# A two-layer linear attention kernel: queries one product sooner and values one product later in each step

## The edit

The order of the products becomes q0, q1, v0, q2, v1, q3, v2, v3 after the four keys, in place of q0, v0, q1, v1, q2, v2, q3, v3. The bank of each follows from its place in the tuple. ScalarE takes `v_hi(1)` after `h_hi(1)`, VectorE takes `v_lo(1)` after `query_after(2)`, and the guard of the last unit's y blocks moves from block 1 to block 0. Nothing is added or removed; the list of the final step on ScalarE and VectorE stays as it was.

```diff
-MIXED = ("k0", "k1", "k2", "k3", "q0", "v0", "q1", "v1", "q2", "v2", "q3", "v3")
+MIXED = ("k0", "k1", "k2", "k3", "q0", "q1", "v0", "q2", "v1", "q3", "v2", "v3")
@@ ScalarE, step
                 if A:
                     k_hi(1)
                     query_exp(1)
-                    v_hi(1)
                     q_hi(0)
                 h_hi(1)
+                if A:
+                    v_hi(1)
                 tanh(3)
@@ VectorE, step
                 silu(1)
                 film_b(3)
                 if A:
-                    v_lo(1)
                     k_lo(0)
                     query_after(2)
+                    v_lo(1)
                 silu(2)
@@ TensorE, ys
                     if final(v):
-                        if t == 1:
+                        if t == 0:
                             pe.wait_ge(dve_q, 4 * v + 4)
@@ TensorE, step
                 if A:
                     for t in range(NT):
-                        values(t)
                         if t < 3:
                             queries(t + 1)
+                        values(t)
```

## The computation

```python
# layer 0: 16 heads of 32; layer 1: 8 heads of 64, same form; x is (16, 512, 512), float32
xn = layernorm(x)
q, k, v = xn @ Wq + bq, xn @ Wk + bk, xn @ Wv + bv     # 512 x 512 weights
k = where(mask, -inf, k); v = where(mask, 0, v)
q = softmax(q, within a head); k = softmax(k, over the 512 tokens)
attn = einsum('bhse,bhsd->bhed', k, v)
y = einsum('bhtd,bhed->bhte', q, attn)
scale, shift = split(silu(emb) @ film_emb_W + b)
h = layernorm(y) * (1 + scale) + shift
x = x + silu(h) @ film_out_W + b                       # then layer 1 on this x
```

## Baseline

| what | value |
|---|---|
| median time | 1628.39 us |
| profiled execution, its span | 1626.06 us, 1622.7 us |
| TensorE (PE) busy | 1571.9 us, 97% |
| VectorE (DVE) busy | 1347.7 us, 83% |
| ScalarE (ACT) busy | 818.4 us, 50% |
| GpSimd (POOL) busy | 1047.4 us, 65% |
| PE waits for a transposed key part before the attention product (L1606) | 6.4 us in 5 waits |
| PE busy from 1060 to 1110 us, inside the loop | 49.99 of 50.00 us |
| mean granted TensorE clock | 0.996 |

### One profiled run, no edit

One profiled execution on the slowest core, in us unless ns is written; L12 is line 12 of the kernel. 1 busy time (PEld: TensorE's weight loads), 2 busy tenths in 40 slices (PEclk: granted clock), 3 DMA queues, 4 the chain that ended last, 5 costly groups with the idle time before them and its releaser, 6 DMA issues.

```text
span 1622.7 us, 29080 instructions
## 1 busy us (share of the span) xinstructions
PE 1571.9 (97%) x9442; PEld 799.0 (49%) x9442; DVE 1347.7 (83%) x2588; ACT 818.4 (50%) x1460; POOL 1047.4 (65%) x1089
## 2 busy tenths in 40 slices
PE   7899999989999999999989999999999999999998
PEld 3445544544445544455544555555455555545554
DVE  6988887788887978988889888888888888888876
ACT  4665445434554435565545644445555544455532
POOL 3676665556665656767767766666766666667644
PEclk9999999999999999999999999999999999999999
DMA  9556876567855767666786666767666666666555
GB/s 293 113 113 152 205 165 148 131 166 172 167 127 137 159 127 158 132 146 144 156 174 128 147 156 150 161 147 164 136 148 149 155 160 150 148 151 143 122 110 143
DMA packets 598655, 245.66 MB, mean 151 GB/s; under 512 B 544822, under 2 KB 553030, under 8 KB 598556
## 3 DMA queue, kind: packets, MB, share of 16 engines
q1 hardware_dynamic: 591756, 234.98, 65.0%
q10 hardware_dynamic: 6800, 9.44, 1.9%
HBM read 76.44 MB, written 33.69 MB: 68 GB/s over the span
## 4 chain that ended last, share of the span: by engine, by line
PE 67%; DVE 15%; issue 5%; POOL 5%; SPq 4%; DMA 3%; ACT 1%; DVEq 0%; POOLq 0%; ACTq 0%
PE ps L1559 57%; PE ps L1606 4%; PE ps L1626 4%; DVE yh L1152 2%; SPq L309 2%; POOL xr L481 1%; DVE yh L1210 1%; SPq L299 1%; DVE qf L1183 1%; DVE ybs L1133 1%; POOL qf L481 1%; DVE Vs L1214 1%; DMA x_mid<-xr 1%; DVE rq L1188 1%; PE ps L1531 1%
## 5 line engine op out<-in xcount | busy, mean ns | idle before, releaser
L1559 PE MATMUL ps<-wsp,xT 128*128 128x512 f16 x3072 | 677.9, 380 | 16.2 <-DVE Vs L1214 12.4
L1559 PEld LDWEIGHTS ps<-wsp,xT 128*128 128x128 f16 x3072 | 296.5, 98 | 372.4 <-DVE Vs L1214 22.2
L1559 PE MATMUL ps<-xT,wsp 128*128 128x512 f16 x1536 | 355.5, 381 | 2.7 <-DMA xT<-khl 2.7
L1559 PE MATMUL ps<-wsp,hT 128*128 128x512 f16 x1536 | 337.6, 379 | 3.2 <-DMA hT<-hhl 3.0
L481 POOL TENSOR_TENSOR xr<-xin,bo 128x512 f32<-128x512 f32 x128 | 160.3, 1283 | 165.7 <-DMA x_mid<-xr 78.6
L705 ACT ACTIVATE kf<-kf,nkmax 128x512 f32<-128x512 f32 x128 | 91.8, 717 | 327.9 <-DVE nkmax L1128 327.8
L1559 PEld LDWEIGHTS ps<-wsp,hT 128*128 128x128 f16 x1536 | 149.8, 98 | 185.1 <-DMA hT<-hhl 4.5
L1559 PEld LDWEIGHTS ps<-xT,wsp 128*128 128x128 f16 x1536 | 147.1, 98 | 164.5 <-issue 7.9
L481 POOL TENSOR_TENSOR qf<-qf,rq 128x512 f32<-128x512 f32 x128 | 171.5, 1340 | 75.1 <-DVE rq L1198 75.1
L481 POOL TENSOR_TENSOR qhl<-qf,qhl 128x512 f16<-128x512 f32 x126 | 150.2, 1192 | 101.1 <-ACT qhl L765 101.1
L481 POOL TENSOR_TENSOR xh<-xh 128x512 f16<-128x512 f32 x126 | 154.3, 1225 | 84.2 <-ACT xh L697 84.1
(11 more groups left out here) (149 smaller groups left out, 2014.0 us busy)
## 6 DMA issues: line engine op xcount, KB each, us to landing
gb<-film_rows SPq DMA_DIRECT2D x32, 512.0 KB, 4.6
x_mid<-xr SPq DMA_DIRECT2D x64, 256.0 KB, 5.0
xin<-x_mid SPq DMA_DIRECT2D x16, 1024.0 KB, 5.5
out<-xr SPq DMA_DIRECT2D x64, 256.0 KB, 4.4
xin<-in_x SPq DMA_DIRECT2D x15, 1024.0 KB, 5.3
madd<-in_mask_BxS_ik SPq DMA_DIRECT2D x16, 256.0 KB, 3.8
wsp<-in_L_cond_W_emb ACTq DMA_DIRECT2D x4, 1024.0 KB, 6.1
madd<-in_mask_BxSx_fk SPq DMA_DIRECT2D x16, 256.0 KB, 3.4
```

The costliest lines, as they stand in the source:

```text
L1559: last = mm(ps[:, into, :], stationary(a, k), moving(b, k), start=(n == 0), stop=(n == 11))
```

## Expected

TensorE, busy 97% of the span, was taken to bound the kernel. From 1628.4 us, less 3 us for the early waits, plus 1.5 us for the final step, the forecast was 1627 us, with an 8 in 10 range of 1621 to 1632.

## On the chip

Slower: a run takes 0.78% more time than it did.

The kernel after took 1640.15 us (median of four runs, 1639.71 to 1640.68) against 1627.0 us before (four runs). The ratio is 1.0078, with a 95% interval of 1.006 to 1.0095: slower by about 13 us. The profiled execution has a span of 1638.2 us.

The account below looks back on a forecast made before the run.

Parts of the forecast that it names:

- TensorE sets the time, and only its idle time can be won: Whole kernel: TensorE is busy 97% of the span; the change alters only order, so it can win only TensorE's idle time.
- The wait for v_lo(0) goes away: Fourth product behind q0: its wait for v_lo(0), 11.5 us in nine waits before the loop, gives way to query_shift(1).
- The slots of v1 and v2 hang on query_shift(1) and query_shift(2): Where VectorE is behind: v1's slot opens 0.72 us sooner, then v2's wait gives back 0.3 to 0.4 us.
- The loop has nothing to win: Loop steps: only tenths of a wait for v_lo(0) per step, so no gain was counted there.
- The nine early waits bring 3 us: Before the loop: nine waits yield 0.35 to 0.7 us each, 3 to 6 us together; 3 us counted after give-back.
- The final step loses 1.5 us: Final step, VectorE's old list kept: v_lo(0) delays it about 0.6 us, v2 waits for query_shift(2); 1.5 us lost, partly hidden.
- The strongest way to slower: query_shift(2) without slack in the loop: twelve steps lose 0.3 us each, the final step 3 us, giving 1635 us.

## Afterwards

### Why the prediction was wrong

The main cause of the loss is that TensorE waits for `query_shift`, the VectorE operation that empties the bank of a query block. In the new order v2 follows q2 in its bank one product (2.6 us) sooner than v3 did in the old one, and VectorE is not done. The waits for `query_shift` rose from 1.7 to 25.4 us, while the 12.4 us of waits for `v_lo` that the change removes are gone. The net of these two, 11.3 us, is most of the 13 us measured (15.5 us between the two profiled spans). Moving the small operation `query_part` behind `query_shift`, with all work kept, took the kernel from 1640.15 us to 1633.0 us (ratio to before 1.0027 instead of 1.0078). With TensorE's new order and the old lists, in which `query_shift(2)` comes later still, it took 1729.6 us.

The deadline can be read in a loop step of the kernel before in which TensorE waits for nothing. The first row begins with v0, the last is `query_shift(2)`:

```profile
1147.07 18.29 PE L1559 MATMUL ps<-wsp,xT 128*128 128x512 f16 x84
...
1155.66 0.74 DVE L1152 SCALAR_TENSOR_TENSOR yh<-yh,yr_std,gb 128x512 f32<-128x512 f32 x1
...
1156.98 1.05 DVE L1218 SCALAR_TENSOR_TENSOR khl<-kf,rk,khl 128x512 f16<-128x512 f32 x1
...
1159.15 0.15 DVE L1193 TENSOR_SCALAR rq<-rq 128x8 f32<-128x8 f32 x1
1159.26 0.69 DVE L1183 TENSOR_TENSOR qf<-ps,nqmax 128x512 f32<-128x512 f32 x1
```

`query_shift(2)` ends at 1159.95, and v3, which needs its bank, begins at 1162.61 (1147.07 + 6 x 2.59): a reserve of 2.7 us. One product sooner leaves 0.1 us. With `v_lo(1)` (0.7 us) no longer ahead of it, 0.7 us would be left by these rows, an estimate. In the kernel after it ended 0.3 us late (at 1124.19, with v2 due at 1123.90), so VectorE took some 1.0 us more for the same list. `film_b(3)`, the last step of the norm of the fourth y block, took 1.53 us in place of 0.74, and `query_part`, a 128x8 scaling, 1.04 us in place of 0.15; against that `query_shift(1)` ended 0.5 us sooner and `k_lo(0)`, the low half of a key part, took 0.74 us in place of 1.05. So the order took nearly all of the reserve, and the longer operations took the rest.

Point by point:

- **TensorE sets the time, and only its idle time can be won.** Right in the main. The work is the same (9442 matmuls), but TensorE's busy time grew by 5.4 us. A row cut in two by a wait counts more: the 84 matmuls that take 18.29 us in one row take 13.11 and 5.35. One wait, told below, also cost clock.
- **The wait for v_lo(0) goes away.** Right: 12.4 us before, none after.
- **The slots of v1 and v2 hang on query_shift(1) and query_shift(2), and two products cost 5.2 us against about 5.6 us on VectorE.** The mechanism was right, the term was too small. From the end of `query_shift(1)` at 1117.32 to that of `query_shift(2)` at 1124.19 the kernel after takes 6.87 us. The prediction took every operation at its length in the old order. (It also calls q2 the fourth product of the second half of a step; it is the fourth behind q0, the fifth of eight. Nothing hangs on that.)
- **The loop has nothing to win, and so it was counted as zero.** This is the step that failed. The prediction charged the late `query_shift(2)` only to steps in which TensorE had waited before. But that product has a new deadline in every step. In the kernel after VectorE works without a pause from the third key block to `query_shift(2)`: from 1104.08 to 1124.19, 20.1 us. In that time TensorE has seven products and three y blocks to do, 7 x 2.59 + 3 x 0.67 = 20.1 us, and in the old order it had an eighth product, so 2.6 us more. The reserve of 2.7 us became 0.3 us too late, and each loop step grew from 46.80 to 47.15 us. The plain steps ahead of the loop did too: most show the same small wait of 0.19 us for `query_shift`, though none had waited at that place before. With `k_lo(0)` (0.74 us) taken out of that chain the loop steps were 46.80 us again (the whole kernel was not faster, 1643.1 us, as the key parts then came late in the steps ahead of the loop), while the same move in the kernel before left its loop at 563.3 against 563.6 us for twelve steps.
- **The nine early waits bring 3 us.** Wrong in sign. In the steps with extra work VectorE is behind by more than a product's slack, and v1 and v2 both wait: 1.01 and 2.37 us in the step behind 852.7 us, where one wait of 2.83 us stood before. The wait of 2.37 us also cost clock: the 48 matmuls behind it took 12.22 us against 10.53, with a granted clock of 0.67 over the first 3.3 us. The steps from 12 to 18 lost 3.7 us together, those from 1 to 12 lost 4.1.
- **The final step loses 1.5 us.** The mechanism held, the size was 3.1 us (40.1 us from the attention product of this step to the last one, against 37.0): its waits for `query_shift` are 0.90 and 2.38 us. The stretch behind the last attention product was 0.8 us shorter. With its lists reordered the waits vanished, but a wait of 3.61 us for the last value block took their place, so these 3.1 us were not shown to be the shifts' alone.
- **The strongest way to slower** (0.3 us in each loop step, 3 us in the final one, 1635 us) was what happened in these two places, with 0.35 and 3.1 us. It was given 0.13. It left out the plain and the loaded steps ahead of the loop, which lost 7.8 us.

The longer operations lie beside operations of GpSimd. `query_part` and `film_b` over the whole kernel, before and then after (busy, mean ns):

```profile
L1193 DVE TENSOR_SCALAR rq<-rq 128x16 f32<-128x16 f32 (+1 forms) x128 | 47.1, 368 | 0.1
L1152 DVE SCALAR_TENSOR_TENSOR yh<-yh,yr_std,gb 128x512 f32<-128x512 f32 x128 | 107.5, 840 | 9.4 <-POOL yr_std L481 9.4
```

```profile
L1194 DVE TENSOR_SCALAR rq<-rq 128x16 f32<-128x16 f32 (+1 forms) x128 | 72.0, 562 | 0.1
L1153 DVE SCALAR_TENSOR_TENSOR yh<-yh,yr_std,gb 128x512 f32<-128x512 f32 x128 | 125.1, 977 | 11.0 <-POOL yr_std L481 10.8
```

These two lines carry 42.5 us of VectorE's change in busy time, which is 38.9 us. GpSimd's rows in the loop step of the kernel after:

```profile
1118.73 1.49 POOL L481 TENSOR_TENSOR qf<-qf,rq 128x512 f32<-128x512 f32 x1
1120.96 1.49 POOL L481 TENSOR_TENSOR qhl<-qf,qhl 128x512 f16<-128x512 f32 x1 [0.74 <-ACT qhl L765]
1122.42 1.15 POOL L481 TENSOR_TENSOR hhl<-yh,hhl 128x512 f16<-128x512 f32 x1
```

`query_part` (1122.55 to 1123.59) ends when the GpSimd operation beside it ends (1123.57). `film_b(3)` (1119.24 to 1120.77) ends 0.55 us behind the end of another one (1120.22).

The Trainium skill, page "SBUF — State Buffer", section "SBUF: two separate sides", says that whichever of the two starts first, GpSimd's operation or one of VectorE in a 2-port mode or with two SBUF inputs (the latter only against a GpSimd operation that reads SBUF), has a shared pair of ports for the whole instruction, and that the other fully blocks. By that `query_part`, if it runs in such a mode, would end 0.15 us and `film_b(3)`, which has two such inputs, 0.74 us behind the GpSimd operation; the rows agree within 0.2 us. They also show what is spared: `query_total` and `query_max`, each with one tensor input, took their usual 0.67 and 0.68 us while GpSimd was at work (1120.96 to 1123.57).

VectorE's busy time as such does not set the kernel's: at 1353.9 us of VectorE busy time, with the same work in a slightly other order, the kernel took 1633.0 us, and at 1341.0 us, below the 1347.7 us of before, it took 1643.1 us, with the waits for late key parts at 9.3 us, against 5.1 us in the kernel with the change alone.

What stays open: with the shifts moved ahead wherever they were late the kernel took 1634.9 us (ratio to before 1.0058). Of the 11.1 us lost between step 1 and the last two steps 2.6 us did not come back, and 16.1 us of waits for `query_shift` were left. Whether the 3.4 us of the last two steps can be had back in the new order was not shown. Why GpSimd's operations fall on `film_b(3)` and `query_part` in the new order was not traced.

### What to carry to other kernels

When products go round a ring of banks, write down for each product which reader its bank waits for and how much work that reader's engine has ahead of it, and compare the two in every step, also in those where nothing waits now: a step that is 100% busy has nothing to win from a reordering but everything to lose. An engine at 83% of the span can be without a pause over the one stretch that has a deadline. Count its operations there at the length they have beside the other engines' work, since a shift of phase made the same operation here twice (0.74 and 1.53 us) or seven times (0.15 and 1.04 us) as long.

### What the runs showed of the hardware

- A wait of TensorE of 2.41 us in an otherwise full loop step brought the granted clock down to 0.53 over the next 3.5 us, and the two products behind it took 7.04 instead of 5.35 us; it came back to full by itself. In the kernel with TensorE's new order and the old lists this happened in nearly every loop step: 4.27 us lost for 2.41 us waited. Waits of 0.2 to 1 us were followed by no such fall in the stretches that were read. Of the longer ones some were and some were not: the clock fell behind waits of 2.18, 2.28 and 2.37 us, and the matmuls ran at full clock behind waits of 2.38, 2.50 and 2.83 us.
- A 128x8 operation of VectorE took 0.15 us alone and 1.04 us when a GpSimd operation had begun 0.13 us before it.
